# An LSTM's low state parts: made on GpSimd in front of its copies, instead of on VectorE

### Which function is being tuned?

```python
def step(carry, xt):
    h, c = carry
    zg = xt @ Wi + h @ Wh + b
    i, f, g, o = jnp.split(zg, 4, axis=-1)
    c = jax.nn.sigmoid(f) * c + jax.nn.sigmoid(i) * jnp.tanh(g)
    h = jax.nn.sigmoid(o) * jnp.tanh(c)
    return ((h, c), h)
```

### What does the change do?

The subtraction moves, unchanged in what it computes, from VectorE's `finish` into GpSimd's loop, ahead of the copy of h. GpSimd now waits for VectorE's h by `dve_step` (four increments of VectorE in each step of a direction, the fourth of them h), and its subtraction raises `state_made`, on which TensorE waits. The helpers `columns` and `units` move out of VectorE's function.

```diff
@@ block.vector, finish(d, s)
                     dve.wait_ge(sems["kept"][d], s + 1)
                     nc.vector.tensor_tensor(h[:, d, :], opened[:, d, :], squashed[:, d, :], ALU.mult).then_inc(dve_step[d], 1)
-                    dve.wait_ge(dve_step[d], s * OWN + 4)
-                    nc.vector.tensor_tensor(columns(d, 1)[:, 1, :, :], units(h[:, d, :]), columns(d, 0)[:, 1, :, :],
-                                            ALU.subtract).then_inc(sems["state_made"][d], 1)
@@ block.gpsimd, chunk(big, q, first)
                         for d in range(2):
                             at = r if d == 0 else r * (-1) + (SUPER - 1)
-                            pool.wait_ge(sems["state_made"][d], s + 2)
+                            pool.wait_ge(dve_step[d], s * 4 + 4)
+                            nc.gpsimd.tensor_tensor(columns(d, 1)[:, 1, :, :], units(h[:, d, :]), columns(d, 0)[:, 1, :, :],
+                                                    ALU.subtract).then_inc(sems["state_made"][d], 1)
                             nc.gpsimd.tensor_copy(past[:, d, q, :, bass.ds(at, 1)].rearrange("p n a -> p (n a)"),
                                                   h[:, d, :]).then_inc(sems["kept"][d], 1)
```

More of the change, by code:

```diff
@@ L1496, in _, with columns, units @@
                                     nc.scalar.activation(squashed[:, d, :], cell[:, d, :], ACT.Tanh).then_inc(sems["squashed"][d], 1)
+            def columns(d, part):
+                at = ROWS + EXPERTS * part
+                return state[:, d, :, at:at + 196].rearrange("p s (e x) -> p s e x", x=49)[:, :, :, 0:48:24].rearrange("p s e k -> p s k e")
+            def units(ap):
+                return ap.rearrange("p (k e) -> p k e", e=EXPERTS)
             @block.vector
@@ L1501, in gate @@
                     return gates[:, d, n * UNITS:(n + 1) * UNITS]
[L1503 to L1508, removed]
                 def twice(ap):
```

### Where does the old version spend its time?

The page is one execution under the profiler, slowest core; times in us unless marked ns, Lnnn a source line. Parts: engine busy times, 40 slices in busy tenths (PEclk is TensorE's granted clock), DMA queues, the critical chain, the costliest instruction groups (busy, mean ns, idle before and its releaser), DMA issues. The chain is left out here.

```text
span 14431.2 us, 1227869 instructions
## 1 busy us (share of the span) xinstructions
PE 13334.1 (92%) x551472; PEld 9529.9 (66%) x551472; DVE 9440.2 (65%) x38430; ACT 6742.3 (47%) x26036; POOL 943.4 (7%) x4275
## 2 busy tenths in 40 slices
PE   7898699899898996999999999999999999999966
PEld 5566422322223224999999999999999999999932
DVE  4895597694893974666666666666666666666611
ACT  3223277284582771444444444444444444444411
POOL 0000000000000000111111111111111111111100
PEclk9999899999998998999999999999999999999988
DMA  0000000201102002000000000000000000000011
GB/s 4 17 19 5 18 7 11 70 2 55 25 2 68 13 11 76 10 12 10 12 10 9 10 10 12 10 12 10 11 8 10 12 10 12 10 12 8 6 37 38
DMA packets 248348, 253.38 MB, mean 18 GB/s; under 512 B 59856, under 2 KB 224192, under 8 KB 239808
## 3 DMA queue, kind: packets, MB, share of 16 engines
q1 hardware_dynamic: 235168, 218.51, 5.3%
q10 hardware_dynamic: 6144, 12.60, 0.6%
q0 software_dynamic: 6688, 17.84, 0.5%
HBM read 137.11 MB, written 84.97 MB: 15 GB/s over the span
## 5 line engine op out<-in xcount | busy, mean ns | idle before, releaser
L1465 PE MATMUL banks<-l_wh,l_state 128*16 128x128 f16 x524288 | 7985.2, 219 | 95.6 <-DVE l_state L1535 15.7
L1465 PEld LDWEIGHTS banks<-l_wh,l_state 128*16 128x16 f16 x524288 | 7309.1, 90 | 771.8 <-DVE l_state L1535 625.4
L1486 ACT ACTIVATE l_gates<-l_z 128x24 f32<-128x24 f32 x4096 | 913.2, 223 | 4083.7 <-DVE l_z L1524 4065.0
L1045 DVE TENSOR_REDUCE r_best<-banks 128x2 f32<-128x1024 f32 x2048 | 2398.3, 1217 | 50.8 <-PE banks L1038 28.5
L1258 ACT ACTIVATE t_probs<-banks 128x512 f32<-128x512 f32 x4096 | 2121.7, 603 | 398.4 <-PE banks L1209 392.6
L1535 DVE TENSOR_TENSOR l_state<-l_opened,l_squashed 128x16 f16<-128x16 f32 x4096 | 952.3, 232 | 1126.8 <-ACT l_squashed L1496 1126.8
L1529 DVE TENSOR_TENSOR l_kept<-l_gates,l_cell 128x8 f32<-128x8 f32 x4096 | 686.1, 168 | 1219.7 <-ACT l_gates L1486 1219.3
L1209 PE MATMUL banks<-g_qs,g_ks 49*128 49x512 f16 x4096 | 1251.1, 393 | 51.6 <-ACT t_probs L1258 34.6
L1522 DVE STREAM_TRANSPOSE l_turned<-banks 128x128 f32<-128x128 f32 x4096 | 1278.4, 312 | 15.2 <-PE banks L1465 15.2
L1568 POOL COPY l_past<-l_h 128x8 f32 x4096 | 809.4, 198 | 7208.7 <-DVE l_state L1540 7208.7
L1491 ACT ACTIVATE l_opened<-l_gates,l_held 128x8 f32<-128x8 f32 x4096 | 1231.3, 301 | 0.0
(11 more groups left out here) (262 smaller groups left out, 7858.0 us busy)
## 6 DMA issues: line engine op xcount, KB each, us to landing
projections<-p_stage SPq DMA_DIRECT2D x128, 512.0 KB, 3.2
l_xin<-projections SPq DMA_DIRECT2D x1024, 64.0 KB
g_qs<-r_turned SPq DMA_DIRECT2D x1024, 0.2 KB
hidden_states<-l_past POOLq DMA_DIRECT2D x128, 128.0 KB, 3.3
b_past<-hidden_states SPq DMA_DIRECT2D x16, 1024.0 KB
m_weights<-in_L_ffn_w SPq DMA_DIRECT2D x192, 64.0 KB, 1.8
g_qs<-f_oT SPq DMA_DIRECT2D x96, 64.0 KB, 2.8
g_ks<-f_oT SPq DMA_DIRECT2D x96, 64.0 KB, 3.5
```

Source lines behind the costliest of these rows:

```text
L1045: return c.nc.vector.tensor_reduce(self.best[:, unit % 2, 2 * m:2 * m + 2], c.psum[:, 4 + 2 * (m % 2):6 + 2 * (m % 2), :], AX, ALU.max)
L1465: last = nc.tensor.matmul(c.psum[32 * j:32 * j + ROWS * HALVES, d, 0:COLS], state[:, d, kind, at:at + ROWS * HALVES], wh[:, part, d, e, k, ...
L1486: nc.scalar.activation(gates[:, d, 0:3 * UNITS], z[:, d, 0:3 * UNITS], ACT.Sigmoid, scale=1 / PRODUCT).then_inc(sems["gated"][d], 1)
```

### How fast was the old version?

| what | before |
| --- | --- |
| time, median of 3 | 14434.32 us |
| the profiled execution's own time | 14432.84 us |
| its span | 14431.2 us |
| mean granted TensorE clock | 0.961 |
| PE busy | 13334.1 us (92%) |
| PEld busy | 9529.9 us (66%) |
| DVE busy | 9440.2 us (65%) |
| ACT busy | 6742.3 us (47%) |
| POOL busy | 943.4 us (7%) |
| idle time of PEld before L1465, all | 771.8 us, 625.4 of it until DVE's `l_state` L1535 |
| first and last transpose of the recurrence, L1522 | 5650.9 and 13718.8 us |

### Did it help?

New time over old: 0.9951, so close to no change.

The changed kernel took 14350.11 us (median of 6, 14327.01 to 14390.75), the kernel before in the same comparison 14430.39 us (median of 6): ratio 0.9951, 95% interval 0.9934 to 0.9968, 80 us less by the medians, 71 us by the ratio. The forecast was 14345 us. The profiles say that only about half of this lies where the forecast had put all of it.

A forecast was written before the change was run, and what follows sets the result against it. The prediction took VectorE's own order, the subtraction queued before the transpose, as the last wait, with the sums' arrival limiting the gain: 14434 - 143 (transpose) + 50 (stalls at stores) = 14341, say 14345 us, range 14220 to 14480.

The forecast's parts named there:

- the last wait there: VectorE's queue before the transpose: the subtraction at 5.24 delays it to 5.34; without it, issue is possible from about 5.14.
- How much comes out: Transpose of TensorE's sums: gains 0.04 to 0.10 us, not the full 0.20, once per full step; 0.07 us x 2048 = 143 us.
- The measure that this rested on: First step's transpose: began at 5650.90, 0.24 us after the first 128 loads' end at 5650.66, estimated at the lower clock.
- or somewhat earlier: Arrival of TensorE's sums: 0.24 us after the loads' end at 5.06 gives 5.30 or earlier, against the old start 5.34.
- That the low parts come in time from GpSimd: GpSimd's subtraction: about 0.3 us, done near 5.7, while PE needs the low parts at about 6.14, except at stores.
- The stores: GpSimd's four stores, 0.75 us each: low parts wait perhaps 1.5 us beyond the slack, 32 times, about 50 us lost.
- The sum: Whole kernel: 14434 - 143 + 50 = 14341, say 14345 us.
- The way to the other side: Strongest way to end slower: sums arrive just at 5.34, store stalls stay, about 14485 us; chance of slower 0.20.

### Why was the prediction right in its time, and only partly in its terms?

**What bounds the recurrence.** The prediction said that the transpose of TensorE's sums stood in VectorE's queue behind the subtraction of the low state parts, and that this was the last wait there. Right: with the subtraction left on VectorE but issued behind the transpose, so that VectorE did all its work, the recurrence fell from 8067.9 to 7993.2 us; with it on GpSimd and the DMA issues moved from GpSimd to SyncE, to 7984.3 us.

**How much comes out.** Without the subtraction in front, the transpose could be issued 0.20 us sooner. The prediction expected the sums to arrive only shortly ahead of the old start of the transpose, so that 0.04 to 0.10 us would be gained in a full step, and took 0.07 us, 143 us in all. This is the term that was mis-sized: 0.038 us and 77 us, worked out as the shortening of 37.1 us plus the 40.1 us of TensorE's waits for GpSimd in the changed kernel. In the trace the distance from the end of the last load to the transpose is 0.24 us in the changed kernel and was 0.28 us before, so 0.04 us could be won, the low end of the range.

The measure that this rested on, 0.24 us behind the loads of the very first transpose, came out right by luck. The prediction called it a measure at the lower clock and took the end of the 128th load for 5650.66 us, from 227 loads in 4.95 us. The rows of the kernel before say otherwise (the second gives PE's and the loads' busy time and count, and the granted clock):

```profile
5647.25 5.56 PEld L1465 LDWEIGHTS banks<-l_wh,l_state 128*16 128x16 f16 x256 [9.65 <-issue]
5647.00:5650.50 3.50, 3.24 (x124) 3.25 (x128) 0.50 0.23 42
```

These are 256 loads from 5647.25 us on; the 227 are what is left of them behind 5647.87 us, and their mean mixes both clocks. The 128th load had started by 5650.50 us and ended at 5650.57 us, so the transpose at 5650.90 us came 0.33 us later. That is the distance at the lower clock; at the full clock it is 0.24 us. So the idea behind "or somewhat earlier", that the full clock brings the sums sooner, holds (by 0.09 us), but it does not apply to the 0.24 us, which already were the distance at the full clock. The step that failed is that the prediction allowed for the faster clock a second time and took 0.07 us.

The two distances go with the matmul's own duration in the trace, 219 ns at the full clock and 314 ns at the lower one (the profile models the ends of matmuls). The Trainium skill, "TensorE: Matmul & The Clock Gate", § Single matmul latency, gives (398 + N) / 2.4 ns at the full clock, 219 ns for these 128 columns; the rows agree. It also gives (219 + N) / 1.2 at the lower clock, 289 ns. The rows have 314 ns there, and they decide.

**That the low parts come in time from GpSimd.** Right: GpSimd's subtraction took 0.235 us, and TensorE waited for it nowhere but behind the stores.

**The stores.** The prediction expected 32 stalls of 1.5 us, 50 us, as GpSimd issues four DMAs for 3 us and the next low parts wait behind them. Measured: 31 stalls, 40.1 us, 1.24 us in the one shown. The cause was shown by moving only the issuing to SyncE: no wait for GpSimd was left, and the recurrence took 7984.3 instead of 8030.8 us.

**The sum.** Forecast for the recurrence 93 us less (143 - 50), measured 37.1 and 41.1 us less in two profiles of the changed kernel. The time was met all the same, 14350 for 14345 us, and that is luck: the rest of the 80 us lay ahead of the recurrence, in stages that the change doesn't touch. Their length moves with the execution: the kernel before began its recurrence at 5650.9 us in one profile and at 5616.3 us in another, with 849 and 778 us at the lower clock ahead of it, the changed kernel at 5585.0 and 5606.4 us, with 689 and 768 us. Its time moves too: in 19 runs of the kernel before the fastest (14367.31 us) had a mean granted clock of 0.967 and the slowest (14446.48 us) of 0.959. In a second comparison the changed kernel came to 0.9975 (0.9961 to 0.9989) of the kernel before, 36 us less (16 to 56; 55 by the medians). The 37 to 41 us of the recurrence lie within this; the first comparison's interval, 0.9934 to 0.9968, begins at 46 us.

**The main cause of the outcome:** the change takes 0.04 us of queueing out of each full step of the LSTM (77 us), and gives half of it back (40 us) where the low parts stand behind GpSimd's DMA issues; about 37 to 41 us are its own. What the first comparison shows beyond that lies ahead of the recurrence, where the profiles differ by their time at the lower clock. That the change has a steady share in this was neither shown nor excluded.

**The way to the other side** that was named, sums that arrive just at the old start and stalls that stay, did not come about, but the room was smaller than forecast: 0.04 us, not 0.07.

### What carries over to other kernels?

An engine with no idle time in front of an operation may still be waiting for data there: estimate when the data arrive (end of the last load plus the time a matmul takes to drain) before the queue in front is priced, since only the difference can be won. If a side product stands in front of a critical operation, try first to issue it behind that operation on the same engine; in this kernel that shortened the recurrence by 75 us, where the move to the other engine gave 37 to 41 us, and it brought no new wait. (The times of the whole kernel, 0.9956 and 0.9975 of the kernel before, do not separate the two beyond their intervals.) Work that is moved to an engine which also issues DMAs inherits the time of the issues, 3 us for four here. And where a comparison gives more than the touched stage shows, profile both kernels again before the rest is credited to the change. A mean over a stretch in which the clock changes is no measure at either clock.

### What did the runs show of the hardware?

- An operation on VectorE issued behind a 0.32 us transpose started 0.24 us after the transpose did, and did not delay the addition that waits for the transposed data (0.35 us behind the transpose with and without it).
- With the subtraction on GpSimd and h's product behind the transpose too, TensorE's loads paused for 1.66 to 2.26 us behind the stores, and 12 of the 31, of 1.87 to 2.25 us, were followed by 3.4 us at the lower clock. In the changed kernel these pauses were 1.04 to 1.63 us, and the clock stayed at its full level behind all 31.
- From the end of the last load to VectorE's transpose of the sums it was 0.24 us at the full clock (median of the changed kernel's 4096) and 0.33 us at the lower one (first transpose, the same in five of the seven profiles).
- The same program, on the same data, had granted clocks of 0.57 and 0.94 in the same 80 us of two executions (not known to be on one chip). The Trainium skill, "TensorE: Matmul & The Clock Gate", § Part 1: The HAM clock gate (the "warmup" mystery), says that the number of slow matmuls differs from run to run of one kernel; the two profiles agree, and here the start of the recurrence moved by 35 us.
- PE's busy time fell from 13334.1 to 12973.2 us with the same matmuls, while that of the loads stayed (9529.9 and 9525.9 us). Of the 361 us, 290 are in the recurrence's own matmuls (7985.2 and 7695.2 us): before, most pauses between loads were 0.17 to 0.22 us, no longer than a matmul's 0.219 us, and hardly showed in PE; the changed kernel's pause of 0.30 us does. The Trainium skill, "Perfetto Trace Analysis", § Identifying the Most-Contended Engine, holds matmul busy time to be a poor measure of how near a kernel is to its limit, and takes the loads' busy time and the achieved arithmetic instead. This pair of profiles agrees as far as the loads go.
